# Plain float32 for the first group's conv1 and even taps, and products of ones ahead of TensorE's first operations

**Profiler page.** The page is one execution under the profiler, slowest core; times in us unless marked ns, Lnnn a source line. Parts: engine busy times, 40 slices in busy tenths (PEclk is TensorE's granted clock), DMA queues, the critical chain, the costliest instruction groups (busy, mean ns, idle before and its releaser), DMA issues. The chain is left out here.

```text
span 143.5 us, 2728 instructions; the slowest of 8 cores (142.6 to 143.5 us)
## 1 busy us (share of the span) xinstructions
PE 122.4 (85%) x805; PEld 108.5 (76%) x805; DVE 94.5 (66%) x331; ACT 82.6 (58%) x193; POOL 80.8 (56%) x158
## 2 busy tenths in 40 slices
PE   0396899789999999999999999999999999955600
PEld 0174665469997988899998899998889999953500
DVE  3214746897688966999832589575587847587660
ACT  3325175779773886851589674368584098173522
POOL 8260059308999894328992048836834891642642
PEclk9999999999999999999999999999999999997555
DMA  4899992000000000000000000000001002001002
GB/s 110 198 347 310 331 354 110 2 0 5 2 2 0 5 0 0 0 2 5 0 0 0 0 5 0 0 0 9 0 0 73 0 2 78 0 0 73 2 0 73
DMA packets 2610, 7.52 MB, mean 52 GB/s; under 512 B 546, under 2 KB 1059, under 8 KB 2083
## 3 DMA queue, kind: packets, MB, share of 16 engines
q1 hardware_dynamic: 2448, 7.34, 15.8%
q10 hardware_dynamic: 148, 0.02, 0.1%
HBM read 6.31 MB, written 1.05 MB: 51 GB/s over the span
## 5 line engine op out<-in xcount | busy, mean ns | idle before, releaser
L1205 POOL TENSOR_TENSOR rstd<-var,half 128x4 f32<-128x4 f32 (+2 forms) x22 | 19.6, 895 | 19.5 <-DVE var L893 19.0
L403 PE MATMUL ps_n<-h_hi,w_hi 128*128 128x256 f32 x72 | 21.2, 295 | 0.3 <-DVE h_lo L981 0.3
L405 PE MATMUL ps_n<-h_hi,w_lo 128*128 128x256 f32 x72 | 20.5, 285 | 0.0
L404 PE MATMUL ps_n<-h_lo,w_hi 128*128 128x256 f32 x72 | 20.5, 285 | 0.0
L810 ACT ACTIVATE x<-res,shift,rstd 128x128 f32<-128x128 f32 x39 | 16.2, 488 | 5.5 <-POOL shift L1216 5.4
L403 PEld LDWEIGHTS ps_n<-h_hi,w_hi 128*128 128x128 f32 x72 | 13.6, 189 | 0.6 <-issue 0.5
L404 PEld LDWEIGHTS ps_n<-h_lo,w_hi 128*128 128x128 f32 x72 | 13.6, 189 | 0.1
L405 PEld LDWEIGHTS ps_n<-h_hi,w_lo 128*128 128x128 f32 x72 | 13.6, 189 | 0.0
L877 DVE BATCH_NORM_STATS2 stats<-res 128x6 f32<-128x128 f32 x48 | 10.7, 282 | 1.8 <-POOL res L1289 1.4
L403 PE MATMUL ps_r<-h_hi,w_hi 128*128 128x264 f32 x32 | 9.7, 304 | 0.0
L1238 POOL TENSOR_TENSOR h_lo<-h,h_hi 128x512 fp32r<-128x512 f32 x3 | 3.9, 1315 | 9.9 <-ACT h_hi L744 9.9
(11 more groups left out here) (278 smaller groups left out, 402.5 us busy)
## 6 DMA issues: line engine op xcount, KB each, us to landing
inputs<-in_inputs SPq DMA_DIRECT2D x3, 1024.0 KB, 16.4
staging<-in_conv SPq DMA_DIRECT2D x1, 1152.0 KB, 10.5
out<-x SPq DMA_DIRECT2D x3, 256.0 KB, 2.1
staging<-in_gates SPq DMA_DIRECT2D x1, 576.0 KB, 14.3
inputs<-in_inputs SPq DMA_DIRECT2D x1, 512.0 KB, 5.7
inputs<-in_inputs SPq DMA_DIRECT2D x2, 256.0 KB, 7.3
matrices<-in_matrices SPq DMA_DIRECT2D x1, 256.0 KB, 7.6
out<-x SPq DMA_DIRECT2D x1, 128.0 KB, 2.0
```

Of the source, the lines that this page charges most:

```text
L403: pe.matmul(ps, wh, hi, start=start, stop=False)
L404: pe.matmul(ps, wh, lo, start=False, stop=False)
L405: return pe.matmul(ps, wl, hi, start=False, stop=stop)
L1205: pool.tensor_tensor(rstd[i][:, c], var[i][:, c], half[:, 0:b - a], ALU.pow).then_inc(s_rstd[i], 1)
```

**Timings so far.**

- time, median of 3: 145.24 us (145.04 to 145.53)
- profiled execution: 145.28 us, span 143.5 us (slowest core)
- TensorE busy: 122.4 us (85%)
- VectorE / ScalarE / GpSimd busy: 94.5 / 82.6 / 80.8 us

**Computes.**

```python
# layer 0: attention          (interp, scores, turn_prob, attend)
sim = (x @ W) @ x.T * adj; out = softmax(mask(sim)) @ x
# layer 1: adj @ (x @ weight) + bias          (aggregate, weigh1)
# layer 2: convolution, messages and a gated unit
xc = transpose(x)
h = relu(bn(conv1d(xc, conv1_w, 0)))          # 1 tap: conv1
h = bn(conv1d(h, conv2_w, 8))                 # 17 taps: taps
x_conv = transpose(relu(h + xc))
A = exp(-dist(s)) * adj;  x_nmp = A @ relu(x @ w_msg.T + b_msg)
gi = concat(x_conv, x_nmp) @ w_ih.T + b_ih;  gh = x @ w_hh.T + b_hh
...
# layer 3: relu(norm_adj @ (x @ W.T + b))
```

**Patch.** Group 0's conv1 runs in two pieces as one plain float32 product from the unsplit weights, and its nine even taps read the unsplit `h1` and weights, where before each was three float32r products. `h1` takes the padded layout of `h_hi`. The weights of conv1 and the even taps are split later, for group 1 on. A tile of ones (in `conv_lo`, not yet in use) is filled by VectorE, and TensorE multiplies it with itself 32 times ahead of its first mask product and seven more times between the steps of the first group; nothing reads these products. `turn_x2` goes in two pieces for group 0, and the lists of all engines have a new order.

```diff
+        ones = conv_lo[:, 0:3 * P]
...
+            def spin(n):
+
+                pe.wait_ge(s_ones_in, 1)
+                for _ in range(n):
+                    pe.matmul(ps_n[:, 0:2 * P], ones[:, 0:P], ones[:, P:3 * P], start=True, stop=True)
...
+            def conv1_whole(a, b):
+
+                pe.wait_ge(s_conv_w, 16)
+                pe.wait_ge(s_x2T, front(b))
+                pe.matmul(bank2(a)[:, cols(a, b)], staging[:, U_CONV1 * P:(U_CONV1 + 1) * P], x2T[0][:, cols(a, b)],
+                          start=True, stop=True).then_inc(s_conv1ps, 1)
...
-                    mm = split_product(ps, unit, h_hi[:, src, :, j:j + width], h_lo[:, src, :, j:j + width], j == 0, j == count - 1)
+                    if g == 0 and k < EVEN_TAPS:
+                        mm = pe.matmul(ps, staging[:, unit * P:(unit + 1) * P], h1[:, src, :, j:j + width], start=j == 0, stop=j == count - 1)
+                    else:
+                        mm = split_product(ps, unit, h_hi[:, src, :, j:j + width], h_lo[:, src, :, j:j + width], j == 0, j == count - 1)
...
-            spread_mask(0); spread_mask(1); interp(0, 2); interp(2, 4); scores(0, 2); scores(2, 4); turn_prob(0, 2)
-            attend(0, 2); turn_prob(2, 4); attend(2, 4); centred_weights(); spread_rows(); spread_mask(2)
-            spread_mask(3); aggregate(0, 2); aggregate(2, 4); weigh1(0, 2); weigh1(2, 4); interp(4, 8); scores(4, 8)
-            turn_x2(0); interp(8, 12); conv1(0); scores(8, 12); message(0); taps(0, 0, 4); turn_prob(4, 8)
...
+            spin(12); spin(4); spin(4); spin(2); spin(2); spin(2); spin(2); spin(2); spin(1); spin(1); spread_mask(0)
+            spin(1); interp(0, 2); interp(2, 4); scores(0, 2); scores(2, 4); spin(1); spread_rows(); spread_mask(1)
+            turn_prob(0, 2); turn_prob(2, 4); attend(0, 2); attend(2, 4); spin(1); spin(1); spin(1); spread_mask(2)
+            spread_mask(3); aggregate(0, 2); aggregate(2, 4); weigh1(0, 2); weigh1(2, 4); interp(4, 8)
+            centred_weights(); spin(1); spin(1); scores(4, 8); turn_x2(0, 2); turn_x2(2, 4); conv1_whole(0, 2)
+            conv1_whole(2, 4); interp(8, 12); message(0); taps(0, 0, 4); scores(8, 12); turn_prob(4, 8); taps(0, 4, 6)
...
-            masked_keys(); logits(0, 2); logits(2, 4); residual0(0, 2); centre_matrix(); residual0(2, 4)
...
+            fill_ones(); masked_keys(); logits(0, 2); logits(2, 4); degrees(0); residual0(0, 2); residual0(2, 4)
...
```

More of the change, by code:

```diff
@@ L50 @@
 U_ODD = U_CONV2 + 1
[L51 to L54, removed]
+PIECES = [(U_ODD, 4, 2), (U_ODD + 8, 4, 2), (U_SUM, 4, 1), (U_SUM + 4, 4, 1), (U_CONV2 + 10, 4, 2),
+          (U_IH_CONV, 3, 1), (U_IH_NMP, 3, 1), (U_HH, 3, 1), (U_CONV1, 1, 1), (U_CONV2, 5, 2)]
+ODD_A, ODD_B, SUM_A, SUM_B, EVEN_B, GATES_A, GATES_B, GATES_C, CONV1, EVEN_A = range(len(PIECES))
+ON_VECTOR = [ODD_A, ODD_B, EVEN_B, CONV1, EVEN_A]
+ON_POOL = [SUM_A, SUM_B, GATES_A, GATES_B, GATES_C]
 GATE_R, GATE_Z, GATE_N = 0, 1, 2
@@ L143, in four_gnn_layers @@
         x2T_b = sb("x2T_b", [W])
-        h1 = sb("h1", [W])
+        h1 = sb("h1", [2, Q, PHW])
         h_hi = sb("h_hi", [3, Q, PHW], F32R)
@@ L215, in bank3, with bank2 @@
             return {12: ps_n, 14: ps_0, 15: ps_z}.get(a, ps_3)
+        def bank2(a):
+            return ps_3 if a == FRONT[1][0] else ps_2
         def mask_bank(g):
-            return (ps_2, ps_h, ps_n, ps_z)[g]
+            return (ps_2, ps_h, ps_3, ps_z)[g]
         def earlier(bank_of, pieces, a):
@@ L230, in four_gnn_layers @@
         s_mask_in, s_rows_in, s_w_se = sem("s_mask_in"), sem("s_rows_in"), sem("s_w_se")
+        s_ones_in = sem("s_ones_in")
         s_one_row, s_mask_bits, s_maskps, s_rowsps = sem("s_one_row"), sem("s_mask_bits"), sem("s_maskps"), sem("s_rowsps")
@@ L310, in phases, with phases_q @@
             return ap.rearrange("p (c r) -> p r c", r=2)
-        def phases_q(tile):
-            return tile.rearrange("p (q c r) -> p r q c", q=Q, r=2)
+        def phases_q(ap, n):
+            return ap.rearrange("p (q c r) -> p r q c", q=n, r=2)
         def row(ap, n):
@@ L354, in split_ready @@
             eng.wait_ge(s_whi, i + 1)
-            if i < FIRST_ON_POOL:
-                eng.wait_ge(s_wlo, i + 1)
+            if i in ON_VECTOR:
+                eng.wait_ge(s_wlo, ON_VECTOR.index(i) + 1)
             else:
-                eng.wait_ge(s_wlo_pool, i - FIRST_ON_POOL + 1)
+                eng.wait_ge(s_wlo_pool, ON_POOL.index(i) + 1)
         def free(eng, sema, value):
@@ L476, in centred_weights, with turn_x2, conv1 @@
                 pe.wait_ge(s_centre, 1)
+                pe.wait_ge(s_mask, GROUPS)
                 pe.matmul(ps_3[:, 0:P], centre[:, :], w3, start=True, stop=True).then_inc(s_w3ps, 1)
-            def turn_x2(g):
-                if g == 0:
+            def turn_x2(a, b):
+                if a == 0:
                     pe.wait_ge(s_rows, 1)
-                free(pe, s_nmphi, g)
-                free(pe, s_nmplo, g)
-                for q in range(g * Q, g * Q + Q):
+                if a == FRONT[1][0]:
+                    pe.wait_ge(s_w3c, 1)
+                free(pe, s_nmphi, a // Q)
+                free(pe, s_nmplo, a // Q)
+                for q in range(a, b):
                     pe.wait_ge(s_x2, q + 1)
-                    mm = pe.transpose(col(ps_2, q), col(x2, q), eye)
+                    mm = pe.transpose(col(bank2(a), q), col(x2, q), eye)
                 mm.then_inc(s_x2Tps, 1)
-            def conv1(g):
-                if g == 0:
+            def conv1_whole(a, b):
[3 more added lines that the diff above has]
+                          start=True, stop=True).then_inc(s_conv1ps, 1)
+            def conv1(a, b):
+                g = a // Q
+                if g == 1:
                     split_ready(pe, CONV1)
+                pe.wait_ge(s_x2T, front(b))
                 pe.wait_ge(s_x2Thi, g + 1)
@@ L505, in message @@
                     pe.wait_ge(s_w_se, 16)
-                pe.wait_ge(s_h1, g + 1)
+                pe.wait_ge(s_x2T, front(g * Q + Q))
+                pe.wait_ge(s_h1, front(g * Q + Q))
                 free(pe, s_gw2, back(g * Q))
@@ L534, in taps @@
             def taps(g, first, last):
-                starts = {0: EVEN_A, 5: EVEN_B, EVEN_TAPS: ODD_A, EVEN_TAPS + 4: ODD_B,
-                          EVEN_TAPS + ODD_TAPS: SUM_A, EVEN_TAPS + ODD_TAPS + 4: SUM_B}
+                odd, total = EVEN_TAPS, EVEN_TAPS + ODD_TAPS
+                starts = {(0, odd): ODD_A, (0, odd + 4): ODD_B, (0, total): SUM_A, (0, total + 4): SUM_B, (0, total + 8): EVEN_B,
+                          (1, 0): EVEN_A, (1, 5): EVEN_B}
                 for k in range(first, last):
-                    if g == 0 and k in starts:
-                        split_ready(pe, starts[k])
+                    if (g, k) in starts:
+                        split_ready(pe, starts[g, k])
                     if k < EVEN_TAPS:
@@ L552, in taps @@
                             pe.wait_ge(s_mask, GROUPS)
-                        pe.wait_ge(s_h1hi, g + 1)
-                        pe.wait_ge(s_h1lo, g + 1)
+                            pe.wait_ge(s_zero, 4)
+                            pe.wait_ge(s_h1, front(Q))
+                        else:
+                            pe.wait_ge(s_h1hi, g + 1)
+                            pe.wait_ge(s_h1lo, g + 1)
                         free(pe, s_z, g)
                     if k == EVEN_TAPS:
+                        if g == 0:
+                            pe.wait_ge(s_h1hi, 1)
+                            pe.wait_ge(s_h1lo, 1)
                         free(pe, s_gr, back(g * Q))
@@ L576, in gates_x @@
                     split_ready(pe, GATES_C)
+                    pe.wait_ge(s_x2Thi, 1)
+                    pe.wait_ge(s_x2Tlo, 1)
                     pe.wait_ge(s_res0, front(FRONT[2][1]))
@@ L642, in aggregate3 @@
                 mm.then_inc(s_out3ps, 1)
-            spread_mask(0); spread_mask(1); interp(0, 2); interp(2, 4); scores(0, 2); scores(2, 4); turn_prob(0, 2)
-            attend(0, 2); turn_prob(2, 4); attend(2, 4); centred_weights(); spread_rows(); spread_mask(2)
-            spread_mask(3); aggregate(0, 2); aggregate(2, 4); weigh1(0, 2); weigh1(2, 4); interp(4, 8); scores(4, 8)
-            turn_x2(0); interp(8, 12); conv1(0); scores(8, 12); message(0); taps(0, 0, 4); turn_prob(4, 8)
-            taps(0, 4, 6); turn_v(0); attend(4, 8); taps(0, 6, 10); distance(0); turn_prob(8, 12); taps(0, 10, 16)
@@ L650, in _ @@
[L650 to L659, removed]
@@ new lines, in _ @@
+            turn_prob(0, 2); turn_prob(2, 4); attend(0, 2); attend(2, 4); spin(1); spin(1); spin(1); spread_mask(2)
+            spread_mask(3); aggregate(0, 2); aggregate(2, 4); weigh1(0, 2); weigh1(2, 4); interp(4, 8)
+            centred_weights(); spin(1); spin(1); scores(4, 8); turn_x2(0, 2); turn_x2(2, 4); conv1_whole(0, 2)
+            conv1_whole(2, 4); interp(8, 12); message(0); taps(0, 0, 4); scores(8, 12); turn_prob(4, 8); taps(0, 4, 6)
```

(125 more changed lines are left out.)

43 lines of the change are left out of this document (removed).

**Estimate beforehand.** The prediction took TensorE as the bound: half pace in the first group's chain, then full from 44 to 120 us. Starting that stretch about 3 us earlier, with a little lost, gave 142.4 us, 140.2 to 145.0 in 8 of 10 cases.

**Effect.** New time over old: 1.0121, so slower.

The change takes 147.38 us against 145.38 us for the kernel before, a ratio of 1.0121 (95% interval 1.0097 to 1.0146).

The account below looks back on a forecast made before the run.

Parts of the forecast that it names:

- gain at the start: First group's chain on TensorE: the fast pace comes earlier, so the full stretch begins about 3 us earlier; estimate 2.5 to 3 us.
- moves work of engines with slack: Rest of the new order: only moves work of engines with slack, the tail stays as it is; no gain or loss priced.
- TensorE's time behind 44 us as full: From 44 to 120 us TensorE has next to no idle time; the end is that stretch's start, its work and a tail.
- seven steps of the first group: Two interps, scores, turn of prob, attend, aggregate, weigh1: a 256-column piece costs 0.43 us instead of 0.86; 2.5 to 3 us.
- its rival: Gaps between dependent early steps drop the pace again despite the ones: about 146.2 us; slower given chance 0.15.
- The plain products: First group's nine taps cost 0.5 us more, conv1 some 0.2; an earlier first tap about cancels that.
- a word on delays: Within the slower case: 0.7 us of extra products and delays from the new order remain, about 146.2 us.

Follow-up runs that it names:

- the one with the join arranged anew: The change with the earlier kernel's lists from the second group on, steps rearranged where the two lists meet; against the kernel before: 146.36 us, 1.0062.

**Why the prediction was wrong.**

The forecast was 142.4 us, faster. It came out 1.9 us slower than the kernel before (147.28 against 145.38 us), for two reasons that weigh about the same in the miss: some 2.1 us lost to the order of the later stages, and 2.1 to 2.6 us of gain at the start that did not come. That the kernel is slower, and not level, is the order's part.

**Main cause: the new order of the later stages, which the forecast put at nothing because it moves work of engines with slack.** The forecast took TensorE's time behind 44 us as full and so as fixed. From the first group's gates to the last group's first aggregate3 the kernel before needs 84.50 us, the change 86.59: 2.09 us more for the same steps, against 0.43 us gained ahead of them. Engines with slack on average still have steps that TensorE needs at one moment. VectorE read the second group's embedding only behind its odd taps, so GpSimd's distance vectors came late and TensorE waited 0.76 us. With that one read moved forward the wait fell to 0.23 us and the second group's stretch from 25.2 to 24.7 us (24.4 before); in a pair of kernels that differ by this move alone, with the old order from the last group's transposes on, the time fell from 147.36 to 146.73 us. In the last group TensorE's own list asks too soon for two operands. The messages stand right behind aggregate3, where before four taps stood ahead of them: 1.16 us pass from one to the other where aggregate3 took 0.81. And the turn of the distance vectors comes right behind the transposes of y, not eight taps later: these took 1.03 us where the same work took 0.36. The vectors were ready at 112.08 us and before at 111.42, but the kernel before asks for them only at 113.90. The two make 1.02 of the 1.07 us that this stretch lost.

With the old order behind the new start on all engines, from the second group on, the stretches from the second group's gates to the last group's first aggregate3 took 60.27 us (60.10 before the change, 61.39 with it) and the time fell from 1.2 to 0.6% above the kernel before. The 0.9 us by which that run is still behind sit, by its trace, where the new start's list meets the old one: the second group's stretch is 1.33 us longer than before the change, 1.32 of it by that group's messages. Two causes remain in question. One is the order at that place: VectorE's masked minimum of one graph took 1.36 us in place of 0.28 while a GpSimd addition ran that the kernel before makes some 7 us earlier. The other is the plain start itself, which leaves low parts of weights to be made there (0.89 and 0.82 us of VectorE, at 47.44 and 54.76 us; the kernel before is done with VectorE's at 28.71 us). No run separates the two, so that a seamless join would be level is argued, not shown.

**The start gained 0.4 us, where 2.5 to 3 were forecast.** The forecast had the products of ones double TensorE's pace for seven steps of the first group, at no cost. The pace was read rightly: 256 plain float32 columns took 0.86 us at the start before, 0.43 us at 8.64 us with the change, and the ones brought that on. Two terms were missed.
- The 32 ones run at the slow pace, 0.21 us each, and end at 7.99 us, so the first interp starts at 8.64 in place of 7.00 us. The forecast priced them at nothing because TensorE would have waited; it waited only until 7.00. That is 1.64 of the 1.99 us that the steps up to the first aggregate gained.
- The fast pace does not hold. On the slowest core the granted clock is 1.00 up to 12 us, on average 0.77 in the next four and 0.50 up to 24, and aggregate and weigh1 run at 1.2 GHz as before. TensorE had been 99% busy from 8 to 12 us and 89% from 12 to 16, and its 1.70 us wait for x1 came after the fall; what made the clock fall there these rows do not tell. The Trainium skill, "TensorE: Matmul & The Clock Gate", Part 1, states that the throttled clock is the default and activity releases it; the rise after the ones agrees. The forecast named the fall of the pace only as its rival, and took all seven steps at the full pace, where only the interps, the scores and the turns of prob had it throughout.

As a check on both: without any ones the kernel took 148.2 us, so they help; with 20 ones ahead of the mask in place of 32 the first interp started at 6.4 to 7.7 us, yet the time stayed at 147.8 us, because the cores differed in when the clock fell: the first aggregate started at 16.93 us on one and at 19.52 on another, and the slowest counts.

**The plain products cost at the start about what was forecast, next to nothing.** A plain tap takes 0.435 us (0.43 forecast, 0.37 split), and the earlier first tap pays for it: with the ones left out of the change, the first group's gates start at 49.4 us on the median core, 49.2 before the change. No run takes out the plain products alone.

The forecast's rival, 146.2 us from a pace that drops again, lay on the right side and had the smaller part of the cause; that the order itself loses time was not among its reasons but for a word on delays.

**What to carry to other kernels.**

In a stage where one engine has no idle time, a new order of the other engines' lists is not free: list, for each step of the full engine, what it waits for and how long before it that now ends, and price the order by those margins and not by average busy shares. Work that only keeps the clock up costs what it overruns the first real input by, and its gain counts only on the slowest core and only as long as the pace holds there. When an old order is put back in parts, each place where two orders meet brings waits of its own (1.0 to 1.45 us here), so compare stretches between fixed marks as well as totals.

**What the runs showed of the hardware.**

The granted clock in the rows is 1.00 at the start of the kernel before and of the change, although the pace there is half (0.21 us for 256 columns of ones): only the pace from start to start tells the level until the first change is recorded. The fall also hits in the middle. In the run that first put the old order behind the new start, from the second group on, TensorE waited at the join and was busy 1.1 of 3 us (54 to 57 us) on core 7 and 0.99 on core 1; then these rows, first of core 7, then of core 1:

```profile
58.00:60.00 2.00, 2.00 (x9) 1.81 (x9) 1.28 (x3) 1.73 (x3) 0.75 (x1) 0.50 0.00 0
```

```profile
58.00:60.00 2.00, 2.00 (x10) 1.64 (x10) 1.76 (x3) 1.73 (x4) 1.23 (x1) 1.00 0.00 0
```

The same gap cost one core half its clock and the other nothing; the second group's gates came 28.2 us after the first group's on core 7 and 27.0 on core 1.

VectorE's masked minimum of one graph takes 0.28 us. Where it began while a GpSimd operation on 512 columns ran, it ended 0.14 to 0.16 us after that: once per core in the kernel before (1.0 us) and three times in the one with the join arranged anew (0.94, 1.36 and 1.36 us), on all eight cores of each.
